# Scores of the memory layer's attention contract 128 rows instead of 64

### Which function is being tuned?

```python
q = (x @ Wq).reshape(b, n, HEADS, DIM) * DIM ** (-0.5)
kv_scores, indices = _pk(x, Wq_pk, pk_keys)
ind = indices + offsets[None, None, :, None]
k = jnp.einsum('bnhk,bnhkd->bnhd', kv_scores, keys_table[ind])
v = jnp.einsum('bnhk,bnhkd->bnhd', kv_scores, values_table[ind])
sim = jnp.einsum('bihd,bjhd->bhij', q, k)
sim = jnp.where(causal, sim, neg)
attn = jax.nn.softmax(sim, axis=-1)
out = jnp.einsum('bhij,bjhd->bhid', attn, v)
return out.transpose(0, 2, 1, 3).reshape(b, n, HEADS * DIM) @ Wo
```

### What was edited?

The query buffer of this stage gets 128 rows. The lower 64 hold the queries as before; the upper 64 are filled with zeros once, ahead of the stage, and no instruction writes them later. The score matmuls now take all 128 rows of the query buffer as weights and all 128 rows of `kv`, keys and values, as the streamed operand. The value rows meet zeros, so the sums stay what they were. The query buffer of the other attention that shares the parent class is made as before.

```diff
@@ class CausalAttention, __init__
-        self.qT = st.sb("qT", [self.dq, 2, SEQ], kind)
+        if fetches:
+            self.qT = st.sb("qT", [self.dq, 2, SEQ], kind)
@@ class RetrievedAttention, __init__
         super().__init__(nc, core, st, D, 1.0, fetches=None)
         self.kv = st.sb("kv", [P, 2, SEQ])
-        self.kT = self.kv[0:D, :, :]
+        self.kT = self.kv[:, :, :]
+        self.qT = st.sb("qT_padded", [P, 2, SEQ])
+
+    def begin(self):
+        super().begin()
+        set_stage(self.nc, "peer_q_padding", [(self.qT[D:P, :, :], 0.0)])
@@ RetrievedAttention.dve_turn
-        nc.vector.tensor_scalar(self.qT[:, u, lo:hi], ps[0:D, 0, 0:hi - lo], 0.125, None, ALU.mult
+        nc.vector.tensor_scalar(self.qT[0:D, u, lo:hi], ps[0:D, 0, 0:hi - lo], 0.125, None, ALU.mult
                                 ).then_inc(self.qk_copied, 1)
```

### What did one profiled run look like?

The page is one execution under the profiler, slowest core; times in us unless marked ns, Lnnn a source line. Parts: engine busy times, 40 slices in busy tenths (PEclk is TensorE's granted clock), DMA queues, the critical chain, the costliest instruction groups (busy, mean ns, idle before and its releaser), DMA issues. The chain is left out here.

```text
span 4851.8 us, 57226 instructions
## 1 busy us (share of the span) xinstructions
PE 4059.2 (84%) x17041; PEld 2402.6 (50%) x17186; DVE 2646.3 (55%) x7749; ACT 1505.9 (31%) x2940; POOL 345.6 (7%) x344
## 2 busy tenths in 40 slices
PE   5448899999999999989999969849598572999778
PEld 4335544544445444446666545538565351444454
DVE  3468878878878865532222222144343636999311
ACT  2114444444444444432222220035332124000211
POOL 0000000000000000000000002011000000455100
PEclk7579999999999999985555558855597555999655
DMA  0103344343434344410000010000100003000000
GB/s 8 45 18 101 91 95 95 78 106 79 103 87 96 85 101 106 108 30 18 13 15 13 15 67 0 1 2 0 25 4 1 0 1 87 0 0 0 1 4 5
DMA packets 139231, 206.77 MB, mean 43 GB/s; under 512 B 34146, under 2 KB 118066, under 8 KB 133751
## 3 DMA queue, kind: packets, MB, share of 16 engines
q1 hardware_dynamic: 138999, 203.99, 17.6%
HBM read 114.61 MB, written 10.03 MB: 26 GB/s over the span
## 5 line engine op out<-in xcount | busy, mean ns | idle before, releaser
L1248 PE MATMUL psum<-pk_W,pk_kv 128*128 128x512 f32 (+1 forms) x2560 | 1203.5, 552 | 10.0 <-issue 9.9
L1479 DVE SCALAR_TENSOR_TENSOR pk_W<-psum,pk_E 128x512 f32<-128x512 f32 (+1 forms) x1280 | 810.5, 633 | 439.3 <-ACT pk_E L1346 406.8
L1346 ACT ACTIVATE pk_E<-psum 128x512 f32<-128x512 f32 (+1 forms) x1280 | 709.1, 555 | 1003.4 <-PE psum L1238 1000.2
L1248 PEld LDWEIGHTS psum<-pk_W,pk_kv 128*128 128x128 f32 x2560 | 465.2, 191 | 173.8 <-issue 27.0
L1237 PE MATMUL psum<-pk_stack,pk_spread 128*128 128x512 bf16 (+1 forms) x1171 | 420.4, 359 | 80.4 <-DVE pk_W L1479 53.4
L2469 PE MATMUL psum<-tree_w,tree_x 128*128 128x512 bf16 x1692 | 381.6, 380 | 113.7 <-PEq L120 91.6
L1238 PE MATMUL psum<-pk_stack,pk_spread 128*128 128x512 bf16 (+1 forms) x1280 | 459.2, 359 | 17.6 <-DMA pk_stack<-pk_marks 9.3
L1237 PEld LDWEIGHTS psum<-pk_stack,pk_spread 128*128 128x128 bf16 x1280 | 125.0, 98 | 444.6 <-DVE pk_W L1479 349.1
L2469 PEld LDWEIGHTS psum<-tree_w,tree_x 128*128 (+1 forms) x1728 | 168.3, 99 | 313.8 <-issue 123.3
L2540 DVE COPY_PREDICATED leaf_acc<-leaf_path,psum 128x512 f32<-128x512 uint32 x468 | 310.1, 729 | 5.5 <-PE psum L2469 2.7
L808 PE MATMUL psum<-peer_kv,peer_qT 64*128 64x128 f32 (+4 forms) x320 | 242.0, 860 | 5.9 <-DVE peer_v L1043 3.4
(11 more groups left out here) (510 smaller groups left out, 5488.0 us busy)
## 6 DMA issues: line engine op xcount, KB each, us to landing
pk_kv<-in_kv SPq DMA_DIRECT2D x40, 2048.0 KB, 7.8
pk_stack<-pk_parts SPq DMA_DIRECT2D x768, 64.0 KB, 2.5
pk_stack<-pk_marks SPq DMA_DIRECT2D x256, 64.0 KB, 2.6
peer_kv<-peer_kept SPq DMA_DIRECT2D x32, 288.0 KB, 2.8
peer_kept<-pk_made SPq DMA_DIRECT2D x32, 256.0 KB, 2.1
tree_weights_x<-in_tree_w SPq DMA_DIRECT2D x32, 256.0 KB, 4.7
pk_stack<-pk_parts SPq DMA_DIRECT2D x192, 32.0 KB, 2.0
dft_cos<-in_cos SPq DMA_DIRECT2D x1, 2596.5 KB
```

Of the source, the lines that this page charges most:

```text
L1248: nc.tensor.matmul(ps[:, 4, 0:N], kv[:, k % 2, c, :], W[:, n % 3, 0:N], start=(c == 0), stop=(c == CHUNKS - 1)).then_inc(acc_done, 1)
L1346: nc.scalar.activation(E[:, n % 2, 0:width(k)], ps[:, 2 + n % 2, 0:width(k)], ACT.Exp).then_inc(e_made, 1)
L1479: nc.vector.scalar_tensor_tensor(W[:, n % 3, 0:width(k)], ps[:, n % 2, 0:width(k)], TOP + 0.5, E[:, n % 2, 0:width(k)], ALU.is_gt, ALU.mul ...
```

### How long did it take before?

| | us |
|---|---|
| three timed runs: median (lowest to highest) | 4871.13 (4862.09 to 4876.69) |
| the profiled execution | 4853.52 |
| its span, first to last instruction | 4851.8 |
| PE busy in the span | 4059.2 (84%) |
| VectorE busy | 2646.3 (55%) |
| ScalarE busy | 1505.9 (31%) |

### Faster or slower?

Change in run time: -4.0%.

The changed kernel took 4677.88 us (median of 4 runs, 4668.31 to 4679.48) against 4868.53 for the kernel before (4 runs, 4862.09 to 4876.69). The ratio is 0.9603, with a 95% interval of 0.9583 to 0.9624: about 4% faster, 191 us. The forecast was 4646 with a range of 4590 to 4790. Direction and cause were right; the gain was some 32 us smaller than forecast.

A forecast was written before the change was run, and what follows sets the result against it. TensorE at half clock was taken to bound the memory layer's attention. From 4853.5 us, 217 for the clock and 9 for gaps, less 1.35 for the fill, gave 4628.5; adding 17.6 for the timed runs made 4646, range 4590 to 4790.

The forecast's parts named there:

- The bound: In the memory layer's attention, TensorE (PE) is the limit: busy 49.59 us of 50, at half clock.
- The fill: Ahead of the first fetch, the added 64x1152 fill costs 1.35 us on the path, between 0.3 and 2.4.
- first case: The clock rises for most of the stage: 4646 us, ends 4590 and 4703, chance 0.74.
- The gaps: At half clock, 128-row scores lose time between matmul records: 1.55 us a head, 50 us over 32 heads.
- the Toeplitz pair: Two 384-column records on 128 rows at half clock take 1.28 us elsewhere, against 1.58 for this stage's 64-row pair.
- Whether the clock rises: In the attention stage, a head's long score products become 128-row work, and the clock was taken to rise.
- A head at full clock: A head takes 11.2 us (2.5 + 7.95 + 0.75), 8.6 less than 19.84.
- The first part: From the value transposes' end to L820 of tile 3, VectorE and ScalarE set the pace: stays 2.5 us.
- The two new waits: At full clock PE waits at L820 of the last tile and L1053 of tile 3: 0.75 us for both.
- How much of it comes: Share of the full-clock gain reached in the stage: 0.82 of 265 us is 217, plus 9 for the rest.
- the ceiling of 265 us: Gain if the whole stage runs at full clock: 28 heads at 8.6 us (241) plus four at 6.0 (24).
- The rival in which the clock comes and goes: The clock falls in most heads at the 2.5 us part and returns at the next scores: 4736 us, chance 0.11.

The follow-up runs named there:

- 65 rows: The changed kernel with scores contracting 65 rows (64 of keys, one of values against zeros) instead of 128: 4870.97 us, ratio 0.9983 to the kernel before.
- the filled wait: The changed kernel plus an unread 512-column product in TensorE's wait in each head: 4601.38 us with 128 rows, 4593.77 with 64.
- the filler runs: The changed kernel with an unread product filling TensorE's wait in each head, on 128 rows (ratio 0.9463) or 64 rows (0.9431).
- the last run: The kernel before, plus one 128-row product of 512 columns a head, placed where TensorE does not wait: 4888.04 us, ratio 1.0024.

### Why was the prediction right, and where its sizes were off?

*The bound.* PE at half clock was the limit; the same records at a higher clock took 197.8 us less. Right.

*The fill.* PE's wait for the first fetch grew from 12.44 to 13.74: 1.3 us, forecast 1.35. (The ends 4590 and 4703 of the first case leave the fill out, which changes nothing.)

*The gaps.* 1.55 us a head were forecast, 0.47 came where the clock stayed down (65 rows). The failed step is carrying the Toeplitz pair over: 1.28 was forecast for 384 columns, 1.44 was measured; and the forecast let the time saved ahead of L820 through, though ScalarE's exponential ends last there. The bound from 1.2 lost to 1.9 gained held.

*Whether the clock rises.* Right, with the reading that rises stand behind dense 128-row work. Too narrow was that most of a head's long products must be of this kind: one product a head did it.

*A head at full clock.* Forecast 11.2, measured 11.75. The first part held: from the end of the value transposes (2189.36 + 0.52) to L821 at 2192.38 is 2.50 us, forecast 2.5. The two new waits priced at 0.75 do not show; the rest of the head is PE without a gap and takes 9.25, where 7.95 was forecast. So two errors partly cancel. The 384 pair takes 0.75 at full clock, not half of 1.28, and the forecast halved every product of the head, where the short ones fall by less. The ten value products of the last tile, before and then after:

```profile
2211.44 1.52 PE L1053 MATMUL psum<-peer_v,peer_pT 128*64 128x64 f32 x10
...
2195.53 0.93 PE L1059 MATMUL psum<-peer_v,peer_pT 128*64 128x64 f32 x10
```

Up to the next scores (2212.88, and 2196.39 above) they took 1.44 us at half clock and 0.86 at full, 0.14 more than half.

*How much of it comes.* This is the term that was mis-sized. The ceiling of 265 us is close to the filled wait's 686.77 - 416.65 = 270.1, in part by luck. The 24 heads inside the batches give 24 x (19.84 - 11.75) = 194 of it, where 24 x 8.6 = 206 was forecast; the rest, 76, comes where batches start and end, where 58 was forecast (four heads at 8.6, four at 6.0, the ends of the batches nothing). Of the ceiling I forecast 0.82 and the rest at the gaps' rate, 226 us; 197.8 came, which is 0.73 of 270.1. That the stage's mean clock reads 0.82 too is chance: a mean of 0.82 is the upper level for 0.64 of the time. The share rested on a stretch of another layer; here PE waits 1.18 us in each head, and the clock fell in 13 of 24. The rival in which the clock comes and goes named this very pause; what happened lies between it (4736) and the forecast (4646). That the pause is the cause of the falls is shown from both sides: filled, the clock stays (the filler runs); left open, it ended every rise of the last run, which does the same work as the kernel with one 128-row product in the wait. It does not end the upper level each time: 11 of the changed kernel's 28 waits did not.

*What stays open.* Why the same wait of 1.18 us ends the upper level in one head and not in the next, and why the same 128-row product is followed by a rise in one head and not in the next; the stage moved by some 14 us between equal lists of instructions (zeros and ones). And why 96 rows in all scores raise nothing inside the heads while a single 96-row product in the wait does at times; that product also closes the wait, and the two were not taken apart.

### What carries over to other kernels?

Where TensorE is busy throughout and yet at half clock, look at how many rows its products contract, and ask two questions apart: what lifts the clock, and what takes it away again. Here zero-padding the long products to 128 rows lifted it, and so did a single 128-row product a head whose result nobody reads; a wait of about 1 us for another engine took it in more than half of the cases. A product whose result nobody reads, put into that wait, was worth some 70 us more than the change alone (4677.88 to 4601.38, and by the ratios, each against its own runs of before, 0.9603 to 0.9463). When speed doubles on one engine, the wait that opens then is the next thing to price, and not for its own length alone.

### What did the runs show of the hardware that was not expected?

- Both levels held for long under nearly the same work: heads with 64-row scores and PE busy 168.27 of 170 us stayed at 0.50 in one kernel, and with PE busy 49.51 of 50 at 1.00 in another, which differs only by 128 instead of 64 rows in one product a head.
- 65 rows took as much from the 384 pair as 128 did (1.44 us in both at half clock), and did not lift the clock inside the batches.
- A wait of 1.18 us, in an engine busy 444.58 of 489.01 us, was enough to end the upper level 17 times of 28.
- Rows of zeros counted like rows of ones, as far as one profile of each can show: stage clock 0.82 and 0.85.
